# Expert results of a token: one row filled by adding sends, in place of two rows added at the end

## The edit

`outs` gets one row per token. The sends of the expert stretch add into it (`compute_op=ALU.add`) and no longer write apart; the row number is the token's own, whichever of its two experts sends. Between two experts POOL waits until both halves' sends have landed. The rows are zeroed in the image stretch by 512 KB stores from a zeroed tile on the SP queue, two images a turn, and POOL waits for all of them ahead of the expert stretch. The last stretch loads 512 KB an image into one of four buffers of half the size, PE turns them straight from there, and DVE's addition of the two rows is gone. POOL's `fill` tile no longer shares space with the weight staging, so its wait for the weights is dropped. Total buffer space stays the same.

```diff
--- before.py
+++ after.py
@@ -65,6 +65,7 @@
     rstd2=78.9, nb2=85.7, xf_a=89.8, xf_b=90.4, xf_turn=91.9, xfc=93.5, logits=98.0, top=98.0, ranks=103.9,
     gate_exp=106.2, rows=112.4, send_0=118.3, send_1=124.5, send_2=129.7, send_3=134.7)
 BUFFERS = 8
+Z_BUFFERS = 4
 W_IMAGES = 4 * HID // TOKENS
 HALF_SENDS = SUBS // 2 * TOP

@@ -156,12 +157,12 @@
         orowf, wpart, wrow = (sb(n, [P, 2 * SUBT]) for n in ("orowf", "wpart", "wrow"))
         orow = sb2("orow", [P, SUBT], U32)

-        z = sb2("z", [P, SUBS, TOP, C])
+        z = [sb(f"z{i}", [P, TOKENS]) for i in range(Z_BUFFERS)]
         image = lambda n: images[:, bass.ds(n, 1), :].rearrange("p n t -> p (n t)")
-        zsum = [t[:, :, 0:C] for t in f_tm]
-
-        stage = [t[:, :, :, :].rearrange("p s k c -> p (s k c)")[:, 0:2 * HID] for t in z]
-        fill = z[1][:, :, :, :].rearrange("p s k c -> p (s k c)")[:, 0:2 * SUBT * ROW].rearrange("p (s r) -> p s r", r=ROW)
+
+        stage, zeros = z[0:2], z[3]
+        fill = z[2][:, 0:2 * SUBT * ROW].rearrange("p (s r) -> p s r", r=ROW)
+

@@ -186,17 +187,19 @@
             logits_done top_steps dtop_ready etop_ready ranks_done gate_steps rows_ready send_due
             table_steps table_ready fill_ready
             xg_turned xh_ready xl_ready up_done gelu_done hi_by_act hi_by_vec lo_done down_done y_out y_turned
-            marks_copied mark_steps y_scaled orow_ready copied masked z_added z_turned result_ready""".split()
+            marks_copied mark_steps y_scaled orow_ready copied masked zeros_ready zeroed z_turned result_ready""".split()
         S = {n: sem(n) for n in names}
         sem2 = lambda name: [sem(f"{name}{i}") for i in range(2)]
-        x_loaded, xr_loaded, x2_stored, w_staged, xg_loaded, outs_sent, z_loaded = map(
-            sem2, ("x_loaded", "xr_loaded", "x2_stored", "w_staged", "xg_loaded", "outs_sent", "z_loaded"))
+        x_loaded, xr_loaded, x2_stored, w_staged, xg_loaded, outs_sent = map(
+            sem2, ("x_loaded", "xr_loaded", "x2_stored", "w_staged", "xg_loaded", "outs_sent"))
+        z_loaded = [sem(f"z_loaded{i}") for i in range(Z_BUFFERS)]
         x2_back, result_stored = sem("x2_back"), sem2("result_stored")
         rows_sent = [sem2(f"rows_sent{par}_") for par in range(2)]
         filled = [sem(f"filled{e}") for e in range(E)]
         block = ctx.enter_context(nc.Block())

         x_v = x.rearrange("b c h w -> b c (h w)")
+        outs_v = outs[0:ALL, :].rearrange("(n p s) c -> n p (s c)", s=SUBS, p=P)
         out_v = out.rearrange("b c h w -> b c (h w)")
         bank_of = lambda t: slice(t * BANK, (t + 1) * BANK)
         tile_of = lambda t: slice(t * TILE, (t + 1) * TILE)
@@ -254,10 +257,10 @@

         def phase3(engine, *pieces):

-            with engine.Fori(0, IMAGES // 2) as r:
-                for piece in pieces:
-                    for par in range(2):
-                        piece(r * 2 + par, par)
+            with engine.Fori(0, IMAGES // Z_BUFFERS) as r:
+                for b in range(Z_BUFFERS):
+                    for piece in pieces:
+                        piece(r * Z_BUFFERS + b, b)


         @block.sync
@@ -294,7 +297,17 @@
                 sp.wait_ge(S["x_turned"], par + 1)
                 load_x(2 + par, par)

+            def zero_outs(first, count):
+
+                for n in range(count):
+                    sp.dma_start(outs_v[first + n], zeros[:, :]).then_inc(S["zeroed"], 16)
+
+            sp.wait_ge(S["zeros_ready"], 1)
+            zero_outs(0, 2)
+            sp.dma_start(outs[ALL:ALL + PAIR, :].rearrange("(p s) c -> p (s c)", p=P), zeros[:, 0:PAIR]).then_inc(S["zeroed"], 16)
+
             def x2_of_turn(r):
+                zero_outs(r * 2, 2)
                 for par in range(2):
                     store_x2((r - 1) * 2 + par, par)
                 for par in range(2):
@@ -359,18 +372,17 @@
             all_pairs = phase2(sp, turn)


-            outs_v = outs[0:TOP * ALL, :].rearrange("(n s p k) c -> n p s (k c)", s=SUBS, p=P, k=TOP)
-
-            def load_z(n, par):
-                sp.dma_start(z[par][:, :, :, :].rearrange("p s k c -> p s (k c)"), outs_v[n]).then_inc(z_loaded[par], 16)
+            def load_z(n, b):
+                sp.dma_start(z[b][:, :], outs_v[n]).then_inc(z_loaded[b], 16)

             for e in range(E):
                 sp.wait_ge(filled[e], 16 * LEAST)
             for j in range(2):
                 sp.wait_ge(outs_sent[j], all_pairs * (16 * SUBT) + 16)
             for n in range(IMAGES):
-                sp.wait_ge(S["z_added"], n + 1)
-                load_z(n, n % 2)
+                if n >= Z_BUFFERS:
+                    sp.wait_ge(S["z_turned"], n - Z_BUFFERS + 3)
+                load_z(n, n % Z_BUFFERS)
             for par in range(2):
                 sp.wait_ge(result_stored[par], 16 * IMAGES // 2)

@@ -561,10 +573,10 @@
             phase2(pe, turn)


-            def result_turn(n, par):
+            def result_turn(n, b):
                 pe.wait_ge(S["result_ready"], n + 1)
-                pe.wait_ge(S["z_added"], n + 3)
-                turn_all(pZ[par], lambda s: zsum[par][:, s, :], SUBS, S["z_turned"])
+                pe.wait_ge(z_loaded[b], (n - b) * (16 // Z_BUFFERS) + 16)
+                turn_all(pZ[b % 2], lambda s: z[b][:, sub_of(s)], SUBS, S["z_turned"])

             pe.sem_inc(S["z_turned"], 2)
             phase3(pe, result_turn)
@@ -721,9 +733,9 @@
             phase2(act, turn)


-            def store(n, par):
+            def store(n, b):
                 act.wait_ge(S["result_ready"], n + 3)
-                act.dma_start(out_v[n], image(n)).then_inc(result_stored[par], 16)
+                act.dma_start(out_v[n], image(n)).then_inc(result_stored[b % 2], 16)

             phase3(act, store)

@@ -866,7 +878,7 @@
                 ft = f_tm[par]
                 Step.at = 0
                 now = lambda: after_step("gate_steps", n, GATE_STEPS)
-                step("gate_steps", ve.tensor_scalar(ft[:, :, COL_ROW], ft[:, :, COL_ROW], 2.0 * TOP * TOKENS, None, ALU.add))
+                step("gate_steps", ve.tensor_scalar(ft[:, :, COL_ROW], ft[:, :, COL_ROW], 2.0 * TOKENS, None, ALU.add))
                 ve.wait_ge(S["etop_ready"], n + 1)
                 step("gate_steps", ve.tensor_scalar(den[par][:, :], etop[par][:, :], 1.0, None, ALU.add))
                 now()
@@ -972,7 +984,7 @@
                 ve.wait_ge(S["y_scaled"], g * 2 + 1)
                 ve.scalar_tensor_tensor(wpart[:, :], m(COL_PICK), float(E - e), m(COL_DGATE), ALU.is_equal, ALU.mult)\
                   .then_inc(S["mark_steps"], 1)
-                ve.scalar_tensor_tensor(orowf[:, :], m(COL_PICK), float(E - e), m(COL_ROW), ALU.is_equal, ALU.add)\
+                ve.tensor_copy(orowf[:, :], m(COL_ROW))\
                   .then_inc(S["mark_steps"], 1)
                 ve.wait_ge(S["mark_steps"], g * MARK_STEPS + 2)
                 ve.tensor_tensor(wrow[:, :], wpart[:, :], m(COL_GATE2), ALU.add).then_inc(S["mark_steps"], 1)
@@ -1024,20 +1036,13 @@
             phase2(ve, turn)


-            def z_add(n, par):
-                ve.wait_ge(z_loaded[par], (n - par) * 8 + 16)
-                ve.wait_ge(S["z_turned"], n + 1)
-                zk = z[par]
-                ve.tensor_tensor(zsum[par], zk[:, :, 0, :], zk[:, :, 1, :], ALU.add).then_inc(S["z_added"], 1)
-
-            def result(n, par):
+            def result(n, b):
                 ve.wait_ge(S["z_turned"], n + 3)
-                ve.tensor_tensor(image(n), pZ[par][:, :], image(n), ALU.add).then_inc(S["result_ready"], 1)
-
-            ve.sem_inc(S["z_added"], 2)
+                ve.tensor_tensor(image(n), pZ[b % 2][:, :], image(n), ALU.add).then_inc(S["result_ready"], 1)
+
             ve.sem_inc(S["result_ready"], 2)
             ve.wait_ge(x2_back, 16 * IMAGES)
-            phase3(ve, z_add, result)
+            phase3(ve, result)


         @block.gpsimd
@@ -1069,10 +1074,9 @@

             def zero_rows(n, par):

-                po.wait_ge(S["w_lo"], 2 * E)
                 po.memset(fill, 0.0).then_inc(S["fill_ready"], 1)
                 po.wait_ge(S["fill_ready"], 1)
-                po.iota(fill[:, :, COL_ROW], [[1, 2 * SUBT]], base=TOP * ALL, channel_multiplier=2 * SUBT,
+                po.iota(fill[:, :, COL_ROW], [[1, 2 * SUBT]], base=ALL, channel_multiplier=2 * SUBT,
                         allow_small_or_imprecise_dtypes=True).then_inc(S["fill_ready"], 1)

             def turn(g, e, next_e, next_g0):
@@ -1082,13 +1086,17 @@
                     po.sem_inc(S["send_due"], 1)
                     for s in range(SUBT):
                         po.indirect_dma_start(outs[:, :], bass.IndirectOffsetOnAxis(ap=orow[j][:, s:s + 1], axis=0),
-                                              y_tm[j][:, s, :], None).then_inc(outs_sent[j], 16)
+                                              y_tm[j][:, s, :], None, compute_op=ALU.add).then_inc(outs_sent[j], 16)
+                if next_e > e:
+                    for j in range(2):
```

(13 more changed lines are left out.)

## The computation

```python
x = x + _L0_conv_ref(_ln_c(x), ...)              # attention over channels, per image
t = _to_tokens(x)
t = t + _L0_ffn_ref(_ln_t(t), Wg, bg, W1, b1, W2, b2)
...
top_w, top_i = top_k(xf @ Wg + bg, 2); top_w = softmax(top_w)
w_dense = sum(one_hot(top_i, E) * top_w[..., None], axis=1)
for e in range(E):
    h = gelu(xf @ W1[e] + b1[e], approximate=False)
    out = out + w_dense[:, e:e + 1] * (h @ W2[e] + b2[e])
```

## Baseline

| | before |
|---|---|
| time, median of 3 | 1039.14 us (1036.53 to 1040.33) |
| time of the profiled execution | 1037.61 us |
| its span | 1035.9 us |
| busy PE / DVE / ACT / POOL | 808.3 / 673.9 / 530.9 / 633.5 us |
| sends of results, POOL `outs<-y_tm,orow` | 276, 304.7 us busy, 1,104 ns each |
| sends of rows, POOL `rows<-f_tm,slot` | 256, 255.0 us busy, 996 ns each |
| DMA | 124.75 MB, mean 120 GB/s |
| chain that ended last | PE 46%, POOL 27%, issue 10%, DMA 8% (`z<-outs` 6%) |

### One profiled run, no edit

The page is one execution under the profiler, slowest core; times in us unless marked ns, Lnnn a source line. Parts: engine busy times, 40 slices in busy tenths (PEclk is TensorE's granted clock), DMA queues, the critical chain, the costliest instruction groups (busy, mean ns, idle before and its releaser), DMA issues.

```text
span 1035.9 us, 17784 instructions
## 1 busy us (share of the span) xinstructions
PE 808.3 (78%) x4507; PEld 722.3 (70%) x4507; DVE 673.9 (65%) x1960; ACT 530.9 (51%) x1113; POOL 633.5 (61%) x598
## 2 busy tenths in 40 slices
PE   3578787777777775522899999999999999995443
PEld 3356665655556654422899999999999999994332
DVE  3567666675767674421677777777787777774454
ACT  2354444443434442201677777777777777773000
POOL 1215878888788888773467676766766666676000
PEclk9667777787878886555999999999999999998555
DMA  5223232323233322131123344324342522242997
GB/s 177 99 81 126 83 121 86 124 92 117 82 123 100 110 98 76 64 117 61 55 79 120 106 123 132 109 80 148 100 145 78 190 80 85 82 159 70 331 328 280
DMA packets 67656, 124.75 MB, mean 120 GB/s; under 512 B 12825, under 2 KB 45634, under 8 KB 67618
## 3 DMA queue, kind: packets, MB, share of 16 engines
q1 hardware_dynamic: 44194, 77.22, 23.8%
q0 software_dynamic: 17088, 35.55, 10.0%
q10 hardware_dynamic: 6336, 11.54, 3.0%
HBM read 65.48 MB, written 58.79 MB: 120 GB/s over the span
## 4 chain that ended last, share of the span: by engine, by line
PE 46%; POOL 27%; issue 10%; DMA 8%; DVE 5%; ACT 2%; SPq 1%; POOLq 1%; DVEq 0%; ACTq 0%
POOL rows L1063 21%; PE pR L383 6%; DMA z<-outs 6%; PE pM L388 6%; PE pM L389 6%; PE pM L390 6%; POOL rstd L1048 4%; PE pT L388 3%; PE pT L390 3%; PE pT L389 3%; PE pX L390 3%; PE pX L388 3%; PE pX L389 3%; POOL rnorm L1053 1%; DMA xg<-rows 1%
## 5 line engine op out<-in xcount | busy, mean ns | idle before, releaser
L1084 POOL DMA_INDIRECT outs<-y_tm,orow x276 | 304.7, 1104 | 169.4 <-DVE y_tm L986 105.2
L1063 POOL DMA_INDIRECT rows<-f_tm,slot x256 | 255.0, 996 | 78.5 <-issue 76.0
L958 DVE TENSOR_TENSOR hl<-t_cm,hh 128x768 fp32r<-128x768 f32 x184 | 176.6, 960 | 48.7 <-ACT hh L689 45.3
L388 PE MATMUL pM<-hh,weights 128*128 128x384 f32 x368 | 128.2, 348 | 0.0
L389 PE MATMUL pM<-hl,weights 128*128 128x384 f32 x368 | 124.2, 338 | 0.0
L390 PE MATMUL pM<-hh,weights 128*128 128x384 f32 x368 | 124.2, 337 | 0.0
L679 ACT ACTIVATE t_cm<-pT,cols 128x384 f32<-128x384 f32 x184 | 97.0, 578 | 43.1 <-PE pT L390 35.4
L383 PE MATMUL pX<-ident,f_tm 128*128 128x128 f32 x192 | 42.7, 396 | 77.2 <-ACT f_tm L577 62.3
L1048 POOL TENSOR_TENSOR rstd<-var,mhalf 128x8 f32<-128x8 f32 x32 | 54.3, 1697 | 70.4 <-DVE var L753 69.8
L679 ACT ACTIVATE t_cm<-pX,cols 128x384 f32<-128x384 f32 x184 | 96.7, 572 | 0.0
L689 ACT ACTIVATE hh<-t_cm 128x768 fp32r<-128x768 f32 x92 | 77.9, 847 | 29.6 <-PE pM L390 24.4
(11 more groups left out here) (151 smaller groups left out, 1839.4 us busy)
## 6 DMA issues: line engine op xcount, KB each, us to landing
xg<-rows SPq DMA_DIRECT2D x92, 198.0 KB
images<-in_x SPq DMA_DIRECT2D x32, 512.0 KB, 4.7
z<-outs SPq DMA_DIRECT2D x16, 1024.0 KB, 7.0
x2d<-images SPq DMA_DIRECT2D x16, 512.0 KB, 4.7
images<-x2d SPq DMA_DIRECT2D x16, 512.0 KB, 6.9
out<-images ACTq DMA_DIRECT2D x16, 512.0 KB, 6.2
rows<-z SPq DMA_DIRECT2D x16, 396.0 KB, 3.2
outs<-y_tm,orow POOLq DMA_INDIRECT x276
```

Of the source, the lines that this page charges most:

```text
L388: pe.matmul(dst, ah, bh, start=start, stop=False)
L958: ve.tensor_tensor(hl[half][:, :], h[half][:, 0:HALF * TILE], hh[half][:, :].bitcast(F32), ALU.subtract)\
L1063: po.indirect_dma_start(rows[:, :], bass.IndirectOffsetOnAxis(ap=slot[par][:, k, s:s + 1], axis=0), f_tm[par][:, s, :], None).then_inc(row ...
L1084: po.indirect_dma_start(outs[:, :], bass.IndirectOffsetOnAxis(ap=orow[j][:, s:s + 1], axis=0), y_tm[j][:, s, :], None).then_inc(outs_sent[ ...
```

## Forecast, written ahead of the run

The prediction took PE to bound the expert stretch and DMA bytes the last one. From 1039 us it summed -27 (last stretch), +5 (expert stretch), +1 (last sends' landing) and +2 (zeroing) to 1020 us, range 1006 to 1049.

## Timing with the edit

New time over old: 1.073, so slower.

| | before | after |
|---|---|---|
| time, median | 1039.74 us (1036.53 to 1041.69, 4 runs) | 1115.97 us (1110.93 to 1116.51, 4 runs) |
| span of the profiled execution | 1035.9 us | 1114.2 us |
| first to last start of a result send | 501.9 to 951.9 us | 503.0 to 1066.3 us |
| a result send on POOL, mean | 1,104 ns | 1,647 ns |
| last stretch, first load to the end of the span | 81.7 us | 44.5 us |

The ratio of after to before is 1.073, with a 95% interval of 1.0701 to 1.0759: the kernel is slower. The last stretch gave back 37 us, and the sends of the expert stretch lasted 113 us longer (563.3 for 450.0).

The account below looks back on a forecast made before the run.

Parts of the forecast that it names:

- What bounds the expert stretch: Expert stretch: PE is busy 99.84 of 100 us, so it pays for anything POOL or DVE cannot hide.
- the price of an adding send: Expert stretch, POOL: six sends occupy 7.9 us of each 9.85 us, about 2 us stay free; +5 us for the stretch.
- The landing: Expert stretch: adding sends land later, mostly inside 3.6 us, some turns delayed; within +5 us that also covers seven waits.
- the forecast +1 us: End of the expert stretch: the last sends land about 1 us later.
- The waits between experts: Expert stretch: seven waits at changes of expert, priced together with delayed turns at +5 us.
- The last stretch: From first load of expert results to the end: bytes set the pace; 16.8 MB at 307 GB/s take 55 us, 27 less.
- The image stretch: Image stretch: zeroing puts 8.4 MB more on engines busy 30%, plus one fill on POOL at the start: +2 us.
- The rival: Expert stretch: adding send costs POOL 1.44 us for 0.96, turn might reach 10.6, time 1047 us; slower by over 0.5%: 0.24.

## Afterwards

### Why the prediction was wrong

**What bounds the expert stretch.** The prediction said that PE is full there and pays only for what POOL or DVE cannot hide. As a statement on the kernel before it held. With adding sends POOL became the bound: six sends filled a turn of 11.7 us, DVE had their data ready 3.3 us (median) before POOL took it up, and PE fell to 85.76 busy us of 100 between 600 and 700 us.

**The step that failed: the price of an adding send.** The sum put the expert stretch at +5 us, because an adding send was taken to cost POOL what a plain one costs and only to land later. The landing was the wrong thing to look at. The main cause of the measured outcome is POOL's time per send: 1,647 ns for 1,104 in the mean, 1.55 for 0.96 us undisturbed. Six with the 0.30 us that stands before each are 11.7 us, 1.83 us above PE's turn of 9.85 us; over 46 turns that is 84 us. From first to last the sends took 113 us more than before, where the sum had 5 for the stretch. Besides these 84 us, 20 are the waits between experts (below); the remaining 9 were not separated, and late landings are a candidate, as one of them left POOL idle for 2.77 us inside an expert. The room for this was small and could be read before: the turn of the kernel before had 1.65 us free on POOL, not the 2 us of the prediction, which left out that 0.30 us stands before the first send of a turn as well. Sends that write in place of adding, nothing else changed, brought the kernel from 1115.97 to 1003.65 us. Plain sends with a POOL memset ahead of each (10.9 us of POOL a turn) lost most of the time again, 1070.9 us; with a smaller memset (9.5 us a turn) the kernel took 1010.73 us. The loss sets in where six sends exceed PE's turn, with no adding at all.

**The landing.** An adding send was forecast to land later, mostly inside the 3.6 us that a half's buffer has. That held: in 70 of 92 halves DVE did wait for a landing, and these waits ended 2.1 us (median) after the half's last send had left POOL, 6 of them later than 3.6 us and the last at 6.9 us. In the kernel before there were 12 such waits, up to 6.2 us. With two adding sends of three per half, POOL had as much room as before and the kernel took 1003.93 us, with a median turn of 9.84 us. The last send of all landed 3.33 us after its start on POOL, for 2.23 us before, so the forecast +1 us for it was right in size; 0.59 of the 1.10 us is POOL's own longer work, and from POOL's end the landing took 1.78 us for 1.27.

**The waits between experts.** They were named, but priced within the same 5 us. With POOL full, each leaves it idle for 2.87 to 3.37 us (0.30 of it the usual gap) with no slack to catch up in. Without them, at two rows a token, the kernel took 1094.28 us, and its sends lasted 20.4 us less: 2.9 us a wait. With plain sends the waits were in the kernel, and the sends lasted 4.9 us more than before the change: 0.7 us a wait at most. A wait on an engine with room is mostly made up for, and the same wait on a full one was paid whole.

**The last stretch.** The forecast was 55 us for 82, 27 us less, at the mean rate of the kernel before. The mechanism, bytes, was right, and the size too small: 44.5 us, 37 us less. The rate rose too, from 324 to 402 GB/s in mid-stretch. A small part of that is fewer gaps: the engines' share was 0.94 before and 1.01, which is full, after. At equal share the rate still rose by about 15% (an estimate from these four numbers). The loads before went in packets under 2 KB, and the new row layout has packets over 2 KB: 17,907 packets for 23.36 MB before, 4,420 for 16.08 MB after. These two answers (packets, MB, rate) are of the DMA view between 958 and 1030 us before, and between 1072 and 1112 us after:

```profile
DMA packets 17907, 23.36 MB, mean 324 GB/s; under 512 B 480, under 2 KB 16114, under 8 KB 17906
```

```profile
DMA packets 4420, 16.08 MB, mean 402 GB/s; under 512 B 495, under 2 KB 495, under 8 KB 4420
```

That the packet size raised the rate was read from these rows and not tried by itself; the mix of reads and writes changed as well, and four buffers stood for two.

**The image stretch.** Forecast +2 us; the first result send started 1.1 us later (503.0 for 501.9). That is too little to read: in the kernel with plain sends, whose image stretch is the same, it started at 498.1 us.

**The rival.** The way to the other side was the right mechanism: a send half as dear again, at 1.44 us, a turn of 10.6 us, 1047 us. Its factor came out (1,647 for 1,104 ns in the mean, 1.49), but it was laid on the undisturbed 0.96 us and not on the mean of 1,104 ns that the page of before gives; 1.5 x 1.104 and 0.30 us, six times, are 11.7 us, the turn that was measured. The rival also left the waits between experts out. The chance of a slower kernel, 0.24, was small for what was known: nothing in the rows of before priced an adding send, and 1.65 us of room on POOL for six sends allow only 0.28 us more each, under a third of a plain send's cost.

**The sum.** In rounded steps from 1039.74: -36 us for the last stretch and all else (1003.65 us with plain sends), +91 us for adding sends without the waits (1094.28 us), +22 us for the waits (1115.97 us).

The Trainium skill bears on this in two places. "DMA: Bandwidth & Descriptors", section "SWDGE vs HWDGE vs iDMA", says that the descriptors of DMAs issued from GpSimd are computed in software there, one pair per DMA operation. The trace agrees in kind: POOL is busy 0.96 us for a plain and 1.55 us for an adding send of the same 128 rows. "Collectives: The Full Stack", section "The bandwidth ceiling", says of collectives that an add in the DMA path reads two sources and takes two read descriptors per chunk; that POOL builds such a second one here is a reading, which no run separates from other extra work on POOL. What the runs do show of it is the packet count below.

### What to carry to other kernels

Moving an addition into the sends was no free work for the DMA engines here: it was paid on the engine that issues them. So compare that engine's new load per turn (sends times mean busy time and gap) with the turn's length before anything else. A step whose cost per item is unknown should be priced by the room it has, and the chance of a loss set by how little that room is. In the traces, when waits for a DMA appear together with an issuing engine that has no gaps, look at the engine first. A wait of several causes can also be put down to the wrong one, so check in the code which buffer each instruction needs. What the larger pieces in the last stretch give without the adding sends was not tried: the kernel with plain sends, 3.3% below before, loads half of the bytes only because it leaves an addition out.

### What the runs showed of the hardware

- An indirect send of 128 rows of 512 bytes cost POOL 0.96 us when it wrote and 1.55 us when it added (medians), whether POOL was full (all three sends) or not (two of three, 1.56 us). The means are 1,104 and 1,647 ns, and 1,770 ns with two of three.
- An adding send makes many more packets. Dropping 92 of 276 adding sends took the software queue from 48,000 to 34,752 packets, 144 a send. The 276 plain sends make 30,912 fewer than the adding ones, 112 a send, which leaves 32 for a plain send of 128 rows: an adding one makes 4.5 times as many. The queue's share of the engines' span rose from 10.0% to 22.7% at the same 35.55 MB; at 18.4%, in the kernel with two sends of three, it cost no time by itself.
- A memset of 128x560 took 597 ns on POOL and one of 128x240 took 325 ns in the mean, so extra load of a known size can be laid beside another operation to find where an engine starts to bind.
- From POOL's end of the last send to its landing passed 1.27 us with plain sends and 1.78 us with adding ones, the other queues being idle.
